# One product of a sort on VectorE, written in another order of loops

**Profiler page.** How to read it: one execution, slowest core, us unless ns; L and a number is a source line. 1 busy time by engine, 2 the same in 40 slices (tenths; PEclk the granted TensorE clock), 3 DMA queues, 4 the chain that set the end, 5 groups by cost and what they waited for, 6 DMA issues and landing times. The chain is left out here.

```text
span 5935.0 us, 77904 instructions
## 1 busy us (share of the span) xinstructions
PE 2725.5 (46%) x19417; PEld 2173.0 (37%) x19417; DVE 3039.9 (51%) x8517; ACT 2088.8 (35%) x6025; POOL 3223.0 (54%) x3339
## 2 busy tenths in 40 slices
PE   4334434444344344343246454544545445454552
PEld 3223323333233233233234444444444444444442
DVE  7445445355355354354234555555555555555557
ACT  3233433433333333333344333333333333333333
POOL 3364564564554654654634555555555555555554
PEclk8556566566565566565557666666666666666665
DMA  2221222222322322322322333333333333333333
GB/s 79 59 80 51 75 74 56 77 70 57 81 62 59 87 57 63 88 56 65 87 57 71 101 100 100 104 99 104 100 100 104 99 105 100 101 104 98 104 100 66
DMA packets 245446, 489.70 MB, mean 83 GB/s; under 512 B 73157, under 2 KB 155198, under 8 KB 245023
## 3 DMA queue, kind: packets, MB, share of 16 engines
q0 software_dynamic: 153968, 371.50, 23.3%
q1 hardware_dynamic: 90350, 112.89, 6.6%
q10 hardware_dynamic: 704, 0.33, 0.0%
HBM read 468.15 MB, written 56.11 MB: 88 GB/s over the span
## 5 line engine op out<-in xcount | busy, mean ns | idle before, releaser
L533 POOL DMA_INDIRECT got<-hk_table,dst x1563 | 1562.0, 999 | 1347.3 <-PE bank L1007 709.4
L1517 POOL DMA_INDIRECT kv<-kv_table,dst_i x1611 | 1522.8, 945 | 1092.7 <-DVE wv_s L1558 637.5
L765 DVE TENSOR_TENSOR acc<-acc,bank 128x129 f32 x2187 | 634.4, 290 | 1227.1 <-remote 562.5
L1005 PE MATMUL bank<-got,oh 128*128 x2187 | 614.5, 287 | 1330.2 <-DVE acc L765 731.3
L1576 DVE TENSOR_TENSOR acc<-acc,bank 128x136 f32 x1611 | 465.6, 289 | 1150.9 <-remote 1096.3
L1678 PE MATMUL bank<-wv_s,oh_f 128*128 128x136 f32 x3222 | 828.1, 409 | 454.1 <-issue 451.5
L1668 PE MATMUL bank<-q,ohT 128*128 x4833 | 562.3, 277 | 880.7 <-issue 573.5
L1678 PEld LDWEIGHTS bank<-wv_s,oh_f 128*128 128x128 f32 x3222 | 701.8, 297 | 570.9 <-issue 567.4
L1108 ACT ACTIVATE oh<-away 128x384 bf16<-128x384 bf16 x733 | 383.1, 523 | 1327.3 <-remote 785.7
L1005 PEld LDWEIGHTS bank<-got,oh 128*128 128x128 bf16 x2187 | 282.8, 129 | 1498.6 <-issue 1152.5
L1668 PEld LDWEIGHTS bank<-q,ohT 128*128 128x128 bf16 x4833 | 414.9, 125 | 973.0 <-issue 955.0
(11 more groups left out here) (223 smaller groups left out, 3359.2 us busy)
## 6 DMA issues: line engine op xcount, KB each, us to landing
lane_r<-lane_of_slot SPq DMA_DIRECT2D x269, 192.0 KB
slots_by_bin<-sorted_chunk SPq DMA_DIRECT2D x637, 61.0 KB
kv<-kv_table,dst_i POOLq DMA_INDIRECT x1611
got<-hk_table,dst POOLq DMA_INDIRECT x1563
kv_table<-qkv SPq DMA_DIRECT2D x12, 512.0 KB, 2.9
hk_table<-hk POOLq DMA_DIRECT2D x6, 772.0 KB, 5.2
out<-o SPq DMA_DIRECT2D x12, 256.0 KB
xs<-in_x SPq DMA_DIRECT2D x3, 768.0 KB, 9.9
```

Source lines behind the costliest of these rows:

```text
L533: g.indirect_dma_start(out=got[:, (tile0[k] + t) % RING0, :], out_offset=None, in_=hk_d, in_offset=bass.IndirectOffsetOnAxis(dst0[:, k % 2 ...
L765: v.tensor_tensor(out=o, in0=o, in1=total0(u)[:, i * W0:(i + 1) * W0], op=ALU.add)\
L1005: t.matmul(o, w, low, start=True, stop=False)
L1517: g.indirect_dma_start(out=kv[:, r, i, :], out_offset=None, in_=kv_d, in_offset=bass.IndirectOffsetOnAxis(dst_i[:, t:t + 1], 0))\
```

**Old kernel.**

| | us |
|---|---|
| median of 3 runs | 5934.59 (5926.59 to 5939.22) |
| the profiled execution's own time | 5936.68 |
| its span | 5935.0 |
| VectorE busy in the span | 3039.9 |
| GpSimd busy | 3223.0 |
| TensorE busy | 2725.5 |
| ScalarE busy | 2088.8 |

**Task.**

```python
edge_index = jnp.stack([src, dst])
h = jnp.maximum(_layernorm(x, axis=-1), 0.0)
x = x + _L0_gnn_ref(h, edge_index, kernel, bias)     # segment_sum(x[col] * ew, row), row = src
h = jnp.maximum(_layernorm(x, axis=-1), 0.0)
x = x + _L1_gnn_ref(h, edge_index, Wq, ...)          # attention over the same edges
```

**Change tried.** The product that writes `val` ran with the step's columns (up to 6) as its innermost loop. From the second superchunk on (k > 0) the 16 low digits are innermost, and the column is the loop outside them. In the innermost loop the numbers `pw` now stand still, `oh_j` is read with a stride of T = 122 elements of two bytes, and `val` is written with a stride of 6 elements. The layout of the three tiles in memory, the values, and every wait and signal stay.

```diff
-                    shape = [P, 2 * BLK, JS, b - a]
-                    v.tensor_tensor(
-                        out=val[:, q % 2, :, :, 0:b - a],
-                        in0=pw[:, :, :, a:b].rearrange("p l w t -> p (l w) t").unsqueeze(2).to_broadcast(shape),
-                        in1=oh_j[:, :, a:b].unsqueeze(1).to_broadcast(shape), op=ALU.mult).then_inc(s_val, 1)
+                    if k == 0:
+                        shape = [P, 2 * BLK, JS, b - a]
+                        o = val[:, q % 2, :, :, 0:b - a]
+                        numbers = pw[:, :, :, a:b].rearrange("p l w t -> p (l w) t").unsqueeze(2)
+                        hot = oh_j[:, :, a:b].unsqueeze(1)
+                    else:
+                        shape = [P, 2 * BLK, b - a, JS]
+                        o = val[:, q % 2, :, :, 0:b - a].rearrange("p l j t -> p l t j")
+                        numbers = pw[:, :, :, a:b].rearrange("p l w t -> p (l w) t").unsqueeze(3)
+                        hot = oh_j[:, :, a:b].rearrange("p j t -> p t j").unsqueeze(1)
+                    v.tensor_tensor(out=o, in0=numbers.to_broadcast(shape), in1=hot.to_broadcast(shape), op=ALU.mult)\
+                     .then_inc(s_val, 1)
```

**Predicted.** VectorE was to bound each turn's first 11 steps, gathers the rest: 9 us early plus half of 8 later, less 3 to 5 returned, net 8 to 9, times 12, about 100 us; forecast 6,050 us, 8 in 10 between 5,960 and 6,230.

**Effect.** Change in run time: +14.0%.

The changed kernel takes 6,765.97 us (median of 8 runs, 6,751.95 to 6,776.61) beside 5,936.66 us for the kernel before (8 runs): a ratio of 1.140, 95% interval 1.1387 to 1.1413, or 829 us more.

What follows compares the result with a forecast made beforehand.

Steps and rivals of the forecast that it cites:

- The direction: Whole kernel: slower, chance 0.82; within 0.2% 0.12; faster by over 0.2% 0.06.
- the product's cost: VectorE's product writing `val`, after the first superchunk: from 953 ns to about 1.75 us, 0.8 us more each.
- The warning beside it: Same product: a strided reduction, 2,915 ns for 1,586 elements 488 bytes apart, warns it could take 2.3 to 2.9 us.
- the prediction's own shares: Each turn: all of the first 11 steps' added VectorE time counts, perhaps half of the later 8 us shows.
- VectorE's time counts early in a turn in full and later by half: First 11 of 21 steps: VectorE sets the pace, 9 us count; then gathers bind, perhaps half of 8 us shows.
- a slower product would relieve GpSimd: GpSimd issues falling on `val` take 1.7 instead of 0.95 us; no longer holding them up may return 3 to 5 us a turn.
- The sum for the case that it had in mind: Whole kernel, product at 1.75 us: net 8 to 9 us a turn, times 12 turns, about 100 us more.

**Why the prediction was wrong.**

It forecast 6,050 us (5,960 to 6,230); the kernel takes 6,766 us. The direction was right, the size was not.

**The main cause of the measured outcome is the write of `val` with two-byte elements 12 bytes apart.** It makes the product 5.29 in place of 0.95 us, 236 times. With `val` stored so that only this write was adjacent, the product fell to 3.04 us and the ratio from 1.140 to 1.059; with only the read of `oh_j` made adjacent the product stayed at 5.26 us and the ratio at 1.139.

**The step that failed** is the product's cost, the term "the new order makes one source stand still, strides the other by 244 bytes and the output by 12, so I expect the slower rate", which put it at 1.75 us. It took the comparison `oh_t` as the pattern, which shares the still source but writes adjacent numbers. That part alone is exact: with both read and write adjacent and the source still, the product takes 1.75 us. The warning beside it, 2.3 to 2.9 us from a reduction that reads 488 bytes apart, came near the read (3.04 us by itself). The prediction had no price for the strided write; it treated it as free beyond the lost fast rate. What the runs showed in its place is 5.29 us: 0.80 us of the increase are the lost fast rate, as forecast, and 3.54 us the strided write. This term makes the miss: with 4.34 us more a product, the prediction's own shares (11 products of a turn in full, 10 by half, nothing given back) come to 12 x (47.7 + 21.7) = 833 us, beside 829 measured. That this is so close is luck, as the shares were each some way off and in opposite directions.

**That VectorE's time counts early in a turn in full and later by half** was roughly right, a little too high and a little too low. With a reduction of 4.4 us, read by nobody, ahead of the eleven early products of each turn, 88% of VectorE's extra time (0.83 to 0.95) showed in the kernel's; for the other ten products it was 61% (0.5 to 0.7). The share grows with the size: with the product at 1.75 us the second stretch of a turn (gathers awaited) grew by 2.0 us, at 3.04 us by 5.7, at 5.29 us by 25.9. The idle time that hides a small addition was nearly used up by the large one: in a turn of the trace VectorE was busy for 58% of this stretch before and for 86% after.

**That a slower product would relieve GpSimd**, giving back 3 to 5 us a turn, had the wrong sign. Gathers that start beside the product mostly last until just after its end, at either rate: up to 1.7 us, 0.8 us after its end, beside the product of 0.95 us, and up to 5.7 us, 0.5 us after its end, beside that of 5.29 us, and the mean gather went from 1.00 to 1.31 us. Even with the product at 1.75 us it rose, to 1.03 us. Beside a one-source reduction of 4.41 us gathers take 0.95 us. The Trainium skill, SBUF — State Buffer, section "SBUF: two separate sides", says that VectorE and GpSimd share a pair of ports under an exclusive lock held for the whole instruction, and that a VectorE operation with two SBUF inputs contends for it with a GpSimd instruction that reads SBUF. The gather reads its row numbers `dst` there, and by that rule, the trace agrees: held beside the product with two inputs in SBUF, free beside the reduction with one. The cost is nevertheless small: with VectorE's steps as long (the added reductions) and the gathers hardly held, the kernel still takes 1.1326 times the time before, against 1.1400, so holding the gathers costs about 44 us of the 829 (20 to 67).

**The sum for the case that it had in mind** came out: with writes and reads both adjacent and the product at 1.75 us the kernel takes 1.0206 times the time before, that is about 6,059 us where the kernel before takes 5,937, and of these some 12 us are that kernel's slower one-hots of digits. The forecast was 6,036 us from the sum and 6,050 as weighed. That agreement is in part luck: the relief of 3 to 5 us a turn did not come, while 123 of VectorE's 199 us more showed, a share of 0.62, where the forecast counted about three quarters.

Granted clock: in one turn, in the stretch until GpSimd's long wait ends and in the next, until the reduction `pos`, it was 0.66 and 0.71 before and 0.56 in both after, closer to TensorE's lower level of 1.2 GHz (0.5), and the mean of TensorE's products that use `val` rose from 276 to 307 ns. The kernel with the added reductions shows the same 307 ns without the strided write. In both kernels these products stood idle for some 495 us, beside 131 before. What the clock costs was not separated from VectorE's length.

**What to carry to other kernels.**

When loops of a VectorE operation are reordered, price each of the three access patterns by itself, the output first: here the lost fast rate made the product 1.8 times as long, while two-byte results written 12 to 16 bytes apart made it 5.5 to 7.3 times as long. An existing instruction is a fair pattern only if its output has the same stride as the new one, not only its sources. And the hidden share of an addition holds for its size: measure the idle time of the stretch against the whole addition, not against its first part.

**What the runs showed that was not expected.**

Products of 128 x 1,536 elements with one source that stands still were also run alone, behind VectorE's last work: float16 written 2, 4, 6, 8, 12, 16 and 32 bytes apart took 1.76, 1.86, 2.71, 3.55, 5.25, 6.94 and 6.56 us. But for the last, their durations follow one account. An element costs 1.04 ns: the product with writes and reads adjacent and one source still takes 1,751 ns, the comparison `oh_t`, of 768 elements fewer, 952. Taking off the 0.15 us by which 1,751 ns exceeds 1,536 x 1.04 ns, and counting how many 16-byte pieces of memory a pattern visits, a float16 write costs about 4.4 ns a piece: (6.94 - 0.15) us / 1,536 = 4.42 ns at 16 bytes; at 12 bytes three pieces serve four elements, (5.25 - 0.15) / 1,152 = 4.43 ns; at 8 bytes (3.55 - 0.15) / 768 = 4.43 ns. At 32 bytes, where each element has a piece to itself as at 16, it is only 4.17 ns, and no run shows why. Float16 reads and float32 writes cost about 1.8 ns a piece: 2.85 and 2.89 us at 16 bytes give 1.76 and 1.78 ns, a read 244 bytes apart (3.04 us) 1.88. The time is the longer of this and 1.04 ns an element. That 16 bytes is the unit is drawn from these fits; why a two-byte write costs 2.5 times a four-byte one is not shown by any run.

The Trainium skill, SBUF — State Buffer, section "Specifications (TRN2)", gives lines of 16 bytes and asks for at least two hits a line for full bandwidth. By that rule, float16 reads and float32 writes agree: 1.76 us at 8 bytes (two a line), 2.21 and 2.19 us at 12. For float16 writes the measurement differs and decides: at 8 bytes, with two hits a line, the product already takes 3.55 us.
